# L0's last three blocks: the product of their heads and both state input products made block by block, and GpSimd's later fills behind the scan's first product

## The chip, the cores and the metric

One Trainium2 chip, all 8 of its cores. Each core runs the same program on its own half of the queries of one of four batches. The metric is the device time of the slowest core in microseconds (us), median over runs.

## The reference, cut to what matters

Four layers in a row on x (4 batches, 512 tokens, 128 features). Only the first one, L0, matters here:

```python
residual = builder_state
x = _layernorm(builder_state, g1, beta1)
base_n = _layernorm(base_state, g1, beta1)
x = residual + _mha(x, base_n, W_qkv, b_qkv, W_o, b_o)
residual = x
xn = _layernorm(x, g2, beta2)
U = (xn @ W_in.T + b_in) @ Bmat
def step(s, u_t):
    s = jax.nn.silu(s @ A.T) + u_t
    return (s, s)
_, states = jax.lax.scan(step, jnp.zeros((builder_state.shape[0], S), U.dtype), U.transpose(1, 0, 2))
ssm_out = jnp.einsum('tbs,sh->bth', states, Cmat)
x = residual + ssm_out
mod = program_probs.mean(axis=1) @ W_prog.T + b_prog
return x + mod[:, None, :]
```

So attention and a residual add give x; x is normalised, goes through two products (W_in, then Bmat) and is the input U of a recurrence over the 512 tokens with a state of 64 numbers. After it come a second attention (L1), a causal one with an own MLP (L2), and a wide causal one (L3).

## The kernel before, in words

Tokens are handled in four blocks of 128 (`NB` = 4, `C` = 128). One core does all four blocks of L0, since the recurrence is serial; the last layers only for its own half.

**Order of work.** `make_plan` writes one list of steps, `plan`, and each engine then walks through that list and issues its share of every step, in order, with waits on semaphores: a count that rises when another engine is done. A step waits for *all* earlier work that the count stands for, not only for its own input. Two shared banks of PSUM, G0 and G1, hold most results that VectorE copies out; `g0_free` and `g1_free` count those copies.

**The prelude** ends with block 0: `back` (product of the heads with W_o), then `state_input(0, 1)`: `ln` (statistics on VectorE, the power -0.5 on GpSimd, line 949), `norm` (VectorE, line 1463), `turn` (transpose on TensorE, line 998, scaled copy to `normedT` on VectorE, line 1501), `u1` (times W_in, copied by ScalarE for block 0, by VectorE otherwise, line 1420), `u2` (times Bmat with 64 rows of weights, copied by VectorE to the lower half of `states_and_inputs`, line 1669) and `prebias`, an add on VectorE (line 1475). The call `merge` lays beside it norm, turn and the query projection of blocks 1 to 3, whose result is cut into three bfloat16 parts on VectorE (`split3`), stored to DRAM and loaded back in another layout (`L_queries<-parts_dram`) through SP's queue; TensorE's `max` products of L0 read them from step 34 on.

**The scan** is 511 steps, t = 1 to 511. Step t is one fp32 product of the state column t-1 (TensorE, written as two matmuls of one column) and one Silu by ScalarE into column t (line 1380). Behind each product stand products of constants that only keep TensorE busy (`WARM`: 512 and 128 columns; where the step has TensorE work of its own only `WARM_LESS`: 256). Everything else is put between the steps: the lists `first` and `chunk` give the order of the work, and the table `STEPS["main"]` gives, entry by entry, the step t behind which each piece stands. At t = 1, 129, 257 and 385 the scan also waits on `g0_free`.

**Around the change** `STEPS["main"]` puts the last `attendedT` of L0 (block 3) at step 107; then `back` for blocks 1 to 3 in one and `ln` at 111, `norm` at 116, `turn` at 120, `u1` at 124, `u2` and `prebias` at 128 (each one for all three blocks, that is 384 columns), and the two halves of `state_out` of block 0 at 133 and 134. In the attention of L1 the first `max` of block 1 stands at step 280. `u2` asserts that its step is at most `first` x 128.

**GpSimd** (from line 905) sets 15 tiles to constants (`FILLS`): four at the very start, three behind the power of `ln` number 1, and the last eight (keys and values of L1, L2 and L3) behind that of `ln` number 3, which is block 0's own one in `state_input(0, 1)`. The powers of later `ln`s stand behind the fills in the same queue. `y_ready` counts the scan's products.

Of the kernel before, what the change touches and what calls it, by code (L numbers as in the profile page):

```python
# [36 lines left out]
NB = T // C  # L37
# [114 lines left out]
class Step:  # L152


    def __init__(self, kind, args, n):
# [6 lines left out]
    "main": [34, 36, 38, 41, 44, 46, 47, 50, 52, 57, 57, 59, 59, 62, 65, 65, 68, 71, 71, 71, 71, 71, 71, 75, 78, 79,  # L162
# [6 lines left out]
    "context": [198, 206, 215, 220, 224, 233, 238, 241, 242],  # L169
# [24 lines left out]
def make_plan():  # L194
# [147 lines left out]
    def u2(first, n):  # L342
        assert now[0] <= first * C
        add("u2", first, n, g0=1)

    def state_input(first, n):
        return norm("x", first, n) + [None, turn("u", "x", first, n), None,
                                      lambda: add("u1", first, n, needs["turned", "u", first], g1=1), None,
                                      lambda: u2(first, n), later("prebias", "L0bprog", "x", first, n, xd=1)]

    def negate(layer, b, half=None):
# [193 lines left out]
    def second(b, by="dve"):  # L545
# [5 lines left out]
        def probs():  # L551
# [10 lines left out]
               after=[values_2x_left, operand_3])] + \  # L562
        [x for b in range(1, NB) for x in products(L0, b)[:-2]] + [back(L0, 1, rest), None] + state_input(1, rest)

# [88 lines left out]
def build(nc, x_dram, ctx_dram, select_dram, consts_dram, ones_dram, params_dram, out_dram):  # L653
# [9 lines left out]
    with ctx:  # L663
# [224 lines left out]
        def _(pool):  # L888
# [54 lines left out]
            for st in plan:  # L943
                if st.kind == "ln":
# [6 lines left out]
                    if st.ln in (1, 3):  # L951
                        pool.wait_ge(rstd_ready, st.ln + 1)
                        for name in FILLS[EARLY:EARLY + 3] if st.ln == 1 else FILLS[EARLY + 3:]:
                            fill(name)
                            pool.wait_ge(fills, filled(name))
# [851 lines left out]
```

## Time and profile before

| | us |
|---|---|
| time, median of 3 runs | 484.57 (484.47 to 487.14) |
| the profiled execution: its own time | 486.35 |
| its span on the slowest core (core 1) | 484.5 |
| spans of the eight cores | 477.3 to 484.5 |
| TensorE busy, matmuls | 453.0 (93%) |
| VectorE busy | 192.8 (40%) |
| ScalarE busy | 156.5 (32%) |
| GpSimd busy | 29.3 (6%) |

The span runs from a core's first instruction to its last; the time also has what lies around it. TensorE's busy time holds the constant products, so its share says nothing of a bound. The granted clock is 1.00 at 2.4 GHz and 0.50 at 1.2 GHz. Rows of a timeline are: start, duration, engine and line, operation, out<-in, and in brackets the idle time of that engine before it with what ended it. Rows of groups end with: busy time, mean ns of one, and the idle time before them.

### The profile page before, as it was taken

What the parts mean: (1) busy time and instruction counts of PE and PEld (TensorE: products, weight loads), DVE (VectorE), ACT (ScalarE), POOL (GpSimd) and SP (SyncE); (2) the same over time, 40 slices, a digit from 0 to 9 for tenths busy, and PEclk for the clock granted to TensorE, in tenths of its full rate; (3) what the DMA queues carried; (4) which work ended last, traced back from release to release, by engine and by line L of the source; (5) the groups of instructions that cost most, each with busy time, mean ns of one, the idle gap of its engine ahead of it and who ended that gap; (6) DMA issues with size and microseconds to landing.
All of it is one profiled execution on the core that took longest, in us unless ns stands there. A gap on an engine that the chain in (4) does not pass through costs nothing.

```text
span 484.5 us, 9684 instructions; the slowest of 8 cores (477.3 to 484.5 us)
## 1 busy us (share of the span) xinstructions
PE 453.0 (93%) x3839; PEld 252.8 (52%) x3839; DVE 192.8 (40%) x573; ACT 156.5 (32%) x635; POOL 29.3 (6%) x61
## 2 busy tenths in 40 slices
PE   7889999999999999999999999999977789789996
PEld 2534556554444554556555545554644444348785
DVE  4740456133221211421352642254374684452622
ACT  3323236222323323272322238323542015134120
POOL 4073000000000000000000000000001000000000
PEclk9989999999999999699999999999999999999999
DMA  8903001200100001000022100011000100000000
GB/s 216 288 17 98 1 1 37 47 3 2 33 1 1 0 1 34 1 1 1 2 50 51 32 1 1 2 34 34 1 0 2 34 1 1 1 1 1 1 7 5
DMA packets 22032, 12.71 MB, mean 26 GB/s; under 512 B 18446, under 2 KB 21470, under 8 KB 21726
## 3 DMA queue, kind: packets, MB, share of 16 engines
q1 hardware_dynamic: 21700, 11.83, 9.2%
q8 instruction: 31, 0.51, 0.4%
q10 hardware_dynamic: 288, 0.27, 0.3%
q14 instruction: 13, 0.11, 0.1%
HBM read 9.11 MB, written 2.98 MB: 25 GB/s over the span
## 4 chain that ended last, share of the span: by engine, by line
PE 78%; DVE 9%; DMA 5%; issue 4%; ACT 2%; POOL 1%; SPq 1%; DVEq 0%; POOLq 0%
PE bank L965 75%; DMA parts_dram<-parts 2%; DVE negmax L1594 2%; PE bank L1220 1%; POOL rstd L949 1%; DMA context<-in_context 1%; DMA L2S_queries<-parts_dram 1%; DVE stats L1449 1%; DMA L2S_keys<-parts_dram 1%; DMA L_queries<-parts_dram 1%; PE bank L998 1%; ACT probs L1359 1%; PE bank L1235 1%; DVE normed L1463 1%; ACT L1380 1%
## 5 line engine op out<-in xcount | busy, mean ns | idle before, releaser
L965 PE MATMUL bank<-warm_columns,warm_weights 128*128 128x512 bf16 (+2 forms) x1023 | 247.4, 313 | 2.6 <-POOL warm_columns L901 1.2
L965 PEld LDWEIGHTS bank<-states_and_inputs,params 128*65 128x65 f32 x1022 | 102.2, 138 | 132.1 <-ACT states_and_inputs L1380 122.5
L1380 ACT ACTIVATE states_and_inputs<-bank 64x1 f32<-64x1 f32 x511 | 83.9, 164 | 202.0 <-PE bank L965 202.0
L965 PE MATMUL bank<-states_and_inputs,params 128*65 128x1 f32 x1022 | 141.2, 207 | 1.2 <-DVE states_and_inputs L1669 0.7
L965 PEld LDWEIGHTS bank<-warm_columns,warm_weights 128*128 128x128 bf16 x1023 | 90.7, 114 | 14.5 <-issue 7.6
L1594 DVE TENSOR_REDUCE negmax<-bank 128x2 f32<-128x320 f32 (+4 forms) x100 | 53.8, 549 | 72.3 <-PE bank L965 71.8
L1359 ACT ACTIVATE probs<-bank 128x512 f32<-128x512 f32 x56 | 32.6, 596 | 30.3 <-PE bank L965 29.5
L949 POOL TENSOR_TENSOR rstd<-rstd 128x1 f32<-128x1 f32 (+2 forms) x19 | 11.3, 592 | 349.7 <-DVE rstd L1454 349.7
L965 PE MATMUL bank<-L_keys,L_queries 96*128 96x160 bf16 (+2 forms) x96 | 24.9, 330 | 1.3 <-DMA L_queries<-parts_dram 0.9
L965 PE MATMUL bank<-L_queries,L_keys 102*128 102x128 bf16 (+4 forms) x224 | 23.3, 244 | 1.4 <-DVE L_queries L1549 0.8
L965 PEld LDWEIGHTS bank<-L_queries,L_keys 102*128 102x128 bf16 (+4 forms) x224 | 17.5, 125 | 8.4 <-DVE L_queries L1549 2.2
L965 PE MATMUL bank<-consts 128*128 128x512 bf16 (+3 forms) x56 | 18.3, 326 | 0.0
L1610 DVE COPY attended<-bank 128x512 f32<-128x512 f32 (+1 forms) x10 | 5.8, 585 | 26.4 <-PE bank L965 26.4
L1420 DVE TENSOR_SCALAR L_keys<-bank,params 64x160 f32<-64x160 f32 x16 | 6.1, 383 | 24.4 <-PE bank L965 24.3
L1549 DVE CAST L_queries<-bank 3x512 bf16<-3x512 f32 (+1 forms) x14 | 9.7, 696 | 12.7 <-PE bank L965 12.7
L1627 DVE RECIPROCAL reciprocals<-bank 128x16 f32<-128x16 f32 (+2 forms) x20 | 4.4, 218 | 23.9 <-PE bank L965 13.2
L965 PEld LDWEIGHTS bank<-L_keys,L_queries 96*128 96x128 bf16 (+1 forms) x96 | 10.8, 128 | 4.5 <-DMA L_queries<-parts_dram 1.1
L965 PE MATMUL bank<-L2S_keys,L2S_queries 96*128 96x512 bf16 x24 | 9.2, 386 | 3.4 <-DMA L2S_keys<-parts_dram 1.8
L1660 DVE TENSOR_TENSOR residual<-bank,residual 128x128 f32<-128x128 f32 (+1 forms) x10 | 3.2, 318 | 21.4 <-PE bank L965 21.4
L965 PE MATMUL bank<-consts,negmax_parts 128*6 128x128 bf16 (+2 forms) x98 | 9.4, 222 | 0.5 <-issue 0.3
L965 PE MATMUL bank<-parts,places 128*96 128x128 bf16 (+1 forms) x120 | 7.9, 223 | 2.0 <-issue 1.1
L965 PE MATMUL bank<-L2S_queries,L2S_keys 102*128 102x128 bf16 x96 | 9.3, 219 | 0.5 <-DVE L2S_queries L1549 0.3
(177 smaller groups left out, 412.0 us busy)
## 6 DMA issues: line engine op xcount, KB each, us to landing
params<-in_params SPq DMA_DIRECT2D x1, 2125.0 KB, 18.4
parts_dram<-parts SPq DMA_DIRECT2D x9, 192.0 KB, 2.3
params<-in_params SPq DMA_DIRECT2D x1, 1670.0 KB, 15.4
L2S_keys<-parts_dram SPq DMA_DIRECT2D x8, 96.0 KB
consts<-in_consts SPq DMA_DIRECT2D x1, 672.0 KB, 19.3
parts_dram<-parts SPq DMA_DIRECT2D x1, 576.0 KB, 3.2
L_queries<-parts_dram SPq DMA_DIRECT2D x2, 288.0 KB
L_queries<-parts_dram SPq DMA_DIRECT2D x6, 96.0 KB
```

The costliest lines, as they stand in the source:

```text
L949: nc.gpsimd.tensor_tensor(RS[0:p, 1, at:at + n], RS[0:p, 0, at:at + n], RS[0:p, 2, at:at + n], ALU.pow).then_inc(rstd_ready, 1)
L965: return nc.tensor.matmul(out, lhsT, rhs, start=start, stop=stop, skip_group_check=True)
L998: ins = nc.tensor.transpose(G0[:, b * C:(b + 1) * C], rows, ident())
L1220: ins = nc.tensor.transpose(G0[:, p * 128:(p + 1) * 128], OS[side][:, p * C:(p + 1) * C], ident())
L1235: nc.tensor.transpose(G1[:, 0:C], CTK[:, side, :], ident()).then_inc(g1_full, 1)
L1359: nc.scalar.activation(out, SBK[st.u % 2][:, 0:w], ACT.Exp).then_inc(p_ready, 1)
L1380: nc.scalar.activation(ZU[0:S, t:t + 1], SCAN[0:S, t:t + 1], ACT.Silu).then_inc(silu_ready, 1)
L1420: return nc.vector.tensor_scalar(out, in_, scale, bias, ALU.mult, ALU.add)
L1449: ins = nc.vector.bn_stats(ST[0:p, at + b, :], src[0:p, first + b, :])
L1549: nc.vector.tensor_copy(*negmax_rows(st)).then_inc(g0_free if st.args[-1] else g1_free, 1)
L1594: nc.vector.tensor_reduce(NMX[:, slot, h0:h0 + n_h], MB[i][:, 0:n_h * n].rearrange("p (h n) -> p h n", h=n_h), AXX, ALU.max, negate=True). ...
L1610: nc.vector.tensor_copy(OS[side][:, 0:n], OB[i][:, 0:n]).then_inc(o_free, 1)
```

## The change

Three edits. `first` calls `back` three times with one block each, and `state_inputs` instead of `state_input` for blocks 1 to 3. The new function keeps norm and turn for all three together and makes `u1` and `u2` for each block alone, with `prebias` behind block 1's. `STEPS["main"]` gets a step for each piece: `back` 108, 110, 112; `ln` 112; `norm` 115; `turn` 120; `u1` and `u2` of block 1 at 122 and 125; `prebias` 126; those of block 2 at 127 and 129; those of block 3 at 130 and 132. The steps up to 107 and from 133 on are the same (in the diff the rest of the table is only laid out anew, and is cut here). GpSimd waits for the scan's first product ahead of the last eight fills.

```diff
--- before.py
+++ after.py
@@ -160,12 +160,13 @@
 
 STEPS = {
     "main": [34, 36, 38, 41, 44, 46, 47, 50, 52, 57, 57, 59, 59, 62, 65, 65, 68, 71, 71, 71, 71, 71, 71, 75, 78, 79,
-        82, 85, 86, 90, 94, 95, 97, 99, 101, 105, 107, 111, 111, 116, 120, 124, 128, 128, 133, 134, 137, 139, 140,
...
+        82, 85, 86, 90, 94, 95, 97, 99, 101, 105, 107, 108, 110, 112, 112, 115, 120, 122, 125, 126, 127, 129, 130,
+        132, 133, 134, 137, 139, 140, 156, 158, 160, 162, 164, 166, 171, 178, 178, 181, 184, 256, 259, 262, 264, 264,
...
     "context": [198, 206, 215, 220, 224, 233, 238, 241, 242],
     "tile": [385, 388, 391, 394, 398, 401, 403, 406, 407, 413, 415, 435, 435, 435, 439, 440, 441, 442, 443, 446, 448,
         450, 450, 455, 456, 458, 467, 484, 486, 489, 491, 493, 495, 498, 500, 501, 504, 507],
@@ -347,6 +348,14 @@
         return norm("x", first, n) + [None, turn("u", "x", first, n), None,
                                       lambda: add("u1", first, n, needs["turned", "u", first], g1=1), None,
                                       lambda: u2(first, n), later("prebias", "L0bprog", "x", first, n, xd=1)]
+
+    def state_inputs(first, n):
+        items = norm("x", first, n) + [None, turn("u", "x", first, n), None]
+        for b in range(first, first + n):
+            items += [lambda b=b: add("u1", b, 1, needs["turned", "u", first], g1=1), None, lambda b=b: u2(b, 1)]
+            if b == first:
+                items.append(later("prebias", "L0bprog", "x", first, n, xd=1))
+        return items
 
     def negate(layer, b, half=None):
         add("negmax", layer, needs["batch", layer.name, b] % SLOTS, half, nm=1)
@@ -560,7 +569,7 @@
         [burst(*[(L0, b) for b in range(1, NB)], before=[values_1],
                between=[warm_between, values_1_left, warm_between, keys_1, warm_between, values_2x, keys_2x],
                after=[values_2x_left, operand_3])] + \
-        [x for b in range(1, NB) for x in products(L0, b)[:-2]] + [back(L0, 1, rest), None] + state_input(1, rest)
+        [x for b in range(1, NB) for x in products(L0, b)[:-2]] + [back(L0, b, 1) for b in range(1, NB)] + [None] + state_inputs(1, rest)
 
     JOINED = burst((L1, NB - 2), (L2S, 0), before=[lambda: values3(2)])
     def to_maxima(b):
@@ -950,6 +959,8 @@
                                             ALU.pow).then_inc(rstd_ready, 1)
                     if st.ln in (1, 3):
                         pool.wait_ge(rstd_ready, st.ln + 1)
+                        if st.ln == 3:
+                            pool.wait_ge(y_ready, 1)
                         for name in FILLS[EARLY:EARLY + 3] if st.ln == 1 else FILLS[EARLY + 3:]:
                             fill(name)
                             pool.wait_ge(fills, filled(name))
```

## Rows read from the trace of the kernel before

**Rows 1.** The page's costliest groups: the Silu of the scan's steps

```profile
L1380 ACT ACTIVATE states_and_inputs<-bank 64x1 f32<-64x1 f32 x511 | 83.9, 164 | 202.0 <-PE bank L965 202.0
```

**Rows 2.** Timeline of core 1 ahead of the scan and at its start

```profile
26.96 1.27 DVE L1463 TENSOR_SCALAR normed<-residual,mean_var,rstd 128x128 f32<-128x128 f32 x1 [0.67 <-POOL rstd L949]
26.99 1.17 POOL L901 MEMSET L_keys<- 96x1280 f32 x1
...
28.29 0.33 PE L998 MATMUL bank<-params,normed 128*128 128x128 f32 x1 [2.39 <-DVE normed L1463]
...
33.37 0.16 ACT L1380 ACTIVATE states_and_inputs<-bank 64x1 f32<-64x1 f32 x1 [1.92 <-PE bank L965]
...
37.67 3.51 POOL L901 MEMSET L2S_keys<- 96x4096 f32 x1
```

**Rows 3.** Groups of VectorE instructions, shapes apart: the norm in the tail

```profile
L1463 DVE TENSOR_SCALAR normed_own<-residual_own,mean_var,rstd 128x128 f32<-128x128 f32 x6 | 2.1, 346 | 2.9 <-POOL rstd L949 2.9
```

**Rows 4.** Window: length; PE, PEld, DVE, ACT, POOL busy; clock; DMA

```profile
29.40:32.80 3.40, 3.40 (x10) 1.32 (x10) 0.29 (x1) 1.65 (x2) 3.23 (x4) 0.50 0.00 0
```

**Rows 5.** Timeline of core 4 ahead of the scan and at its start

```profile
25.92 1.27 DVE L1463 TENSOR_SCALAR normed<-residual,mean_var,rstd 128x128 f32<-128x128 f32 x1 [0.67 <-POOL rstd L949]
...
29.36 0.43 PE L965 MATMUL bank<-L_attended,params 128*64 128x128 f32 x2
...
29.72 0.91 PE L965 MATMUL bank<-normedT,params 128*128 128x384 f32 x2
29.83 0.29 DVE L1669 COPY states_and_inputs<-bank 64x128 f32<-64x128 f32 x1 [1.81 <-PE bank L965]
...
30.73 0.16 ACT L1380 ACTIVATE states_and_inputs<-bank 64x1 f32<-64x1 f32 x1 [0.40 <-PE bank L965]
```

**Rows 6.** Timeline of core 1, steps 108 to 134 of the scan

```profile
99.26 0.28 PE L965 MATMUL bank<-states_and_inputs,params 128*65 128x1 f32 x2
99.29 0.35 DVE L1420 TENSOR_SCALAR attendedT<-bank,params 128x128 f32<-128x128 f32 x1 [0.42 <-PE bank L1235]
...
99.57 0.16 ACT L1380 ACTIVATE states_and_inputs<-bank 64x1 f32<-64x1 f32 x1 [0.37 <-PE bank L965]
...
102.03 0.16 ACT L1380 ACTIVATE states_and_inputs<-bank 64x1 f32<-64x1 f32 x1 [0.70 <-PE bank L965]
...
105.97 0.28 PE L965 MATMUL bank<-states_and_inputs,params 128*65 128x1 f32 x2
...
106.75 0.68 DVE L1501 TENSOR_SCALAR normedT<-bank,params 128x384 f32<-128x384 f32 x1 [0.85 <-PE bank L998]
...
109.25 0.16 ACT L1380 ACTIVATE states_and_inputs<-bank 64x1 f32<-64x1 f32 x1 [0.68 <-PE bank L965]
...
111.77 0.56 DVE L1669 COPY states_and_inputs<-bank 64x384 f32<-64x384 f32 x1 [1.96 <-PE bank L965]
...
112.70 0.16 ACT L1380 ACTIVATE states_and_inputs<-bank 64x1 f32<-64x1 f32 x1 [1.69 <-PE bank L965]
...
115.36 0.16 ACT L1380 ACTIVATE states_and_inputs<-bank 64x1 f32<-64x1 f32 x1 [0.37 <-PE bank L965]
```

**Rows 7.** Timeline of TensorE, core 1, in the tail: two idle times

```profile
375.79 0.33 PE L998 MATMUL bank<-params,normed 128*128 128x128 f32 x1 [1.36 <-DVE normed L1463]
...
387.44 0.39 PE L965 MATMUL bank<-L2S_keys,L2S_queries 96*128 96x512 bf16 x1 [1.84 <-DMA L2S_keys<-parts_dram]
```

**Rows 8.** Window of core 1 behind the second of them

```profile
388.00:392.00 4.00, 2.87 (x13) 0.67 (x12) 4.00 (x7) 0.00 (x0) 0.00 (x0) 1.00 0.00 0
```

**Rows 9.** Window of core 1: L0's query loads end

```profile
47.00:48.00 1.00, 1.00 (x9) 0.41 (x9) 0.00 (x0) 0.33 (x2) 0.00 (x0) 1.00 0.24 78
```

**Rows 10.** Timeline of VectorE, core 1: first use of these queries

```profile
51.26 0.66 DVE L1594 TENSOR_REDUCE negmax<-bank 128x3 f32<-128x480 f32 x1 [14.18 <-PE bank L965]
```

**Rows 11.** Spans and mean granted clock of two cores

```profile
core 2: 481.8 us, clock 0.982
core 3: 478.5 us, clock 0.996
```

10 rows, old and new, of the table STEPS are left out of this document.

## The prediction, made before the changed kernel was run

> **What bounds the kernel now.** I read the page's list of costly groups first. The Silu of the scan's steps runs 511 times for 83.9 us and ScalarE sat idle for 202.0 us before it, waiting on TensorE [rows 1]: product, Silu, next product is one serial chain, these two shares alone 286 us. Whatever TensorE does between two products is free until the next product comes late. So two things count: when the scan starts, and which steps are longer than the regular one.
>
> Next the timeline ahead of the scan. The reader is to see that `normed` of block 0 took 1.27 us on VectorE, beginning at 26.96, while GpSimd's first later fill began at 26.99 and TensorE sat idle 2.39 us for it [rows 2]. The same operation takes 0.346 us as mean of six where GpSimd is quiet [rows 3]. Then the granted clock: core 1 had it at 0.50, the 1.2 GHz level, from 29.4 to 32.8 [rows 4], just behind that idle time. Core 4 has the same 1.27 us, but no drop: its first Silu is at 30.73, 4.81 us after `normed` began [rows 5]; core 1 needs 33.37 - 26.96 = 6.41 [rows 2]. By the same windows of the other cores, six of the eight dropped there.
>
> Last the timeline of the steps 107 to 134. A regular step has a Silu that waited 0.37 us and runs 0.16: 0.53 us from step to step. The reader looks for larger idle times before a Silu [rows 6].
>
> **The change part by part.**
>
> *The wait ahead of the fills.* The eight later fills begin at 26.99 and the last one at 37.67 runs 3.51, so they end at 41.18: 14.2 us of GpSimd [rows 2]. Behind the new wait they start when the scan's first product is done, some 6 us later now. `normed` then has GpSimd quiet: 1.27 - 0.35 = **0.92 us** off the path, in every core. That lies wholly on the path, since the transpose, both state products and the scan hang on it in a row. What is queued behind the wait on GpSimd is only the fills and then the rstd of blocks 1 to 3, wanted at step 112, over 59 us after the scan's start (112 x 0.53); the fills end at step 28 or so. The first of their users (the L1 values of the burst at step 71) comes far behind.
>
> *The clock.* TensorE's idle time falls from 2.39 to 2.39 - 0.92 = 1.47 us. The trace has idle times of that size in the tail: 1.36 us, also for a `normed`, and 1.84 us for a transfer [rows 7]; the clock behind the longer one stood at 1.00, the 2.4 GHz level [rows 8], and no core dropped behind the shorter one. I therefore take it that the clock stays. That gives what separates the two cores: 6.41 - 4.81 = **1.60 us**. Bounds: 0 (it falls all the same) and 1.60 (a core that had not dropped gains 0, but such a core is not the slowest).
> The Trainium skill (TensorE: Matmul & The Clock Gate, "What's actually happening") says that the clock depends on how busy the engine was recently and that what is watched runs free of the kernel, so that the point differs from run to run. The trace agrees as far as six of eight cores dropped at the same place. By the rule alone an idle time of 1.47 us could still be caught in some core, which is the first rival.
>
> *Back, block by block.* Before: six products at step 111, Silu behind them waits 0.70 instead of 0.37 [rows 6]: 0.33 lost. After: two products each at steps 108, 110 and 112. One pair in a step is free: the Silu at 115.36 follows the step with the first pair of `state_out` and waited 0.37 [rows 6]. But `back` waits for all of `attendedT`, and the last one, issued at step 107, is copied by VectorE until 99.29 + 0.35 = 99.64, while step 108 starts at 99.26 [rows 6]. From the end of a copy to the next Silu it is 0.37 with nothing between (the copy of `u2` ended at 111.77 + 0.56 = 112.33, Silu at 112.70), and a pair between adds at most 0.36 (29.36 to 29.72 [rows 5]), and I put its least at 0.21, an estimate from 0.43 of which half overlaps what follows. So Silu 109 comes at 100.22 to 100.37 instead of 99.57 + 0.53 = 100.10: 0.12 to 0.27 lost, I take 0.17. Three short adds on VectorE replace one long, beside the scan.
>
> *u1, block by block.* Before: the two products of 384 columns at step 124: 0.68 against 0.37 [rows 6], 0.31 lost. After: pairs at 122, 127, 130. The turn of all three blocks stays whole at step 120, and its `normedT` ends at 106.75 + 0.68 = 107.43, with step 120 at 105.97 [rows 6]. Step 122 starts at 107.03, so its pair waits for that copy: Silu 123 at 108.01 to 108.16 instead of 105.97 + 3 x 0.53 + 0.31 = 107.87. 0.14 to 0.29 lost, I take 0.20. The other two pairs come steps later: free.
>
> *u2, block by block.* Before: at step 128, one step ahead of the step that reads it, so that products and a copy of 0.56 stood in the chain: 1.69 against 0.37 [rows 6], 1.32 lost. After: block 1's at step 125, four steps (2.1 us) early, which hides the pair and a copy of 0.29 [rows 5]. Blocks 2 and 3 at 129 and 132. A pair of `u2` with 64 rows of weights needs 0.36 and seems to start later in its step than others: 0 to 0.12 lost at each of steps 125 and 129, I take 0.12. The one at 132 is one step ahead of `state_out` at 133, which waits for its copy: pair begins 0.14 to 0.34 into the step, copy starts 0.47 later (29.36 to 29.83) and runs 0.29, then 0.37 and a pair to the next Silu. With the later start this is 1.10 + 0.37 + 0.36 = 1.83 after step 132 begins, where 1.37 is regular: 0.46; with the earlier start and 0.21 it is 0.11. I take 0.36. Six more entries of the plan bring no other wait: steps from 133 on keep their numbers.
>
> Steps 107 to 134: gain 0.33 + 0.31 + 1.32 = 1.96, loss 0.17 + 0.20 + 0.24 + 0.36 = 0.97, net **0.99 us** (0.62 to 1.59).
>
> *VectorE beside the moved fills.* The cuts of L0's queries for blocks 1 to 3 run in the first 4 us of the scan, now as before beside fills, only beside the first ones instead of the later. Their loads end by 47.8 (transfer share 0.24 in 47 to 48 [rows 9]), and the first use is the `negmax` at 51.26 [rows 10], its product some 0.5 us earlier: some 3 us of cover. I charge nothing. If the cover went, see the third rival.
>
> **Sum.** 0.92 + 1.60 + 0.99 = 3.51 us. Made against the profiled execution (486.35 us, with 1.85 around its span of 484.5): 482.8. That execution lies 1.78 above the median shown, so on the median's scale 484.57 - 3.51 = **481.1 us**, 0.7% less. A measurement of this kernel can tell about 1% from no change.
>
> **The rivals.**
> 1. *The clock still falls ahead of the scan* in the slowest core. For: six of eight cores did. Against: two idle times as long without a drop. It keeps 0.92 + 0.99: 482.7 us. 14%.
> 2. *The low stretch behind step 280 stays away.* In the profile three cores lost the clock in the scan after waiting for L1's queries at step 280; cores 2 and 3, with scan starts 0.24 apart, ended at 481.8 and 478.5 [rows 11], so it costs 3.3. If no core has it, 481.1 - 3.3 = 477.8 us. For: cores will start closer together. Against: nothing in the change touches that transfer. 12%.
> 3. *The moved fills hold up the cuts of L0's queries* (slower). If VectorE's cuts wait for one memset after another, from 1.17 us (the first) to 3.51 (the last) [rows 2], the stored parts can come 1.17 + 3.51 = 4.7 us late; from 3 us on, step 34 waits, up to 1.7 us, and a wait of TensorE inside the scan is what preceded the low clock in rival 2: 3.3 more. 481.1 + 5.0 = 486.1 us. Against: the cuts already ran beside fills. 5%.
> The Trainium skill (SBUF: State Buffer, "SBUF: two separate sides") says that GpSimd and a VectorE copy in its two-port form lock each other out for whole instructions. The trace agrees at `normed`, which ended 0.07 us after the first memset did (28.23 and 28.16 [rows 2]). By it the cuts wait anew at each memset.
> 4. *The split brings nothing*: each of the three new waits costs its upper bound and the two-pair steps are not free, 0.99 is gone: 482.1 us. 7%.
>
> **How the numbers follow.** The forecast has 62%, the rivals 14, 12, 5 and 7. The range for 8 in 10 takes in rivals 1 and 4 whole, and half of rival 2: 478.3 to 484.0. Faster by over 1% means below 479.7: rival 2 and the forecast's low edge, 0.15. Slower by over 1% (above 489.4) needs rival 3 with a second low stretch: 0.02. Within 1%: 0.83.
>
> **What would show it.** `normed` ahead of the scan at 0.35 us with the fills behind the first product; first Silu 4.81 - 0.92 = 3.9 us after `normed` begins, clock 1.00 throughout; Silu to Silu over steps 107 to 134 about 1 us shorter, idle times of 0.5 to 0.8 before the Silus of 109, 123 and 134 and none of 1.69 at 129. Wrong would be: a stretch at 0.50 ahead of the scan, a wait at step 34 or 129, or a slowest core that is set by something behind step 280.

## The result, and the profile after

The changed kernel took 483.81 us (median of 20 runs, 481.76 to 485.96) against 485.38 (20 runs, 482.11 to 487.65): ratio 0.9963, 95% interval 0.9945 to 0.998, by that ratio some 1.8 us less (1.0 to 2.7; the medians differ by 1.57). The forecast was 3.51 us less. Its profiled execution (481.76 us, span 480.0) was the shortest of its 20, while that of the kernel before was longer than the median, so the two traces, compared as wholes, show more gain than there is. I compare them stage by stage, in all eight cores. The lines of the file have moved by 9 or 11: the Silu is now L1391, `normed` L1474, the products' helper L976, the fills L910, the store of `parts` L875.

*Ahead of the scan* (timeline of core 6, the slowest):

```profile
26.22 0.34 DVE L1474 TENSOR_SCALAR normed<-residual,mean_var,rstd 128x128 f32<-128x128 f32 x1 [0.67 <-POOL rstd L958]
...
26.62 0.33 PE L1009 MATMUL bank<-params,normed 128*128 128x128 f32 x1 [1.46 <-DVE normed L1474]
...
29.84 0.23 PE L976 MATMUL bank<-states_and_inputs,params 128*65 128x1 f32 x2
...
30.11 0.17 ACT L1391 ACTIVATE states_and_inputs<-bank 64x1 f32<-64x1 f32 x1 [0.40 <-PE bank L976]
30.19 1.17 POOL L910 MEMSET L_keys<- 96x1280 f32 x1 [4.01 <-PE bank L976]
```

`normed` fell from 1.27 us [rows 2, 5] to 0.34. TensorE is idle for 1.46 us, forecast 1.47. The first fill waits for the first product of the scan. The first Silu comes 30.11 - 26.22 = 3.89 us behind `normed`'s start. It is 3.89 in every one of the eight cores, and none has the clock at 0.50 there. Before, two cores had 4.82 and six 6.09 to 6.41.

*Steps 107 to 135* (timeline of ScalarE, core 6; the idle time in brackets is to be compared with the regular 0.37):

```profile
93.05 0.16 ACT L1391 ACTIVATE states_and_inputs<-bank 64x1 f32<-64x1 f32 x1 [0.53 <-PE bank L976]
...
104.57 0.17 ACT L1391 ACTIVATE states_and_inputs<-bank 64x1 f32<-64x1 f32 x1 [0.56 <-PE bank L976]
...
107.99 0.16 ACT L1391 ACTIVATE states_and_inputs<-bank 64x1 f32<-64x1 f32 x1 [0.43 <-PE bank L976]
...
111.24 0.16 ACT L1391 ACTIVATE states_and_inputs<-bank 64x1 f32<-64x1 f32 x1 [0.63 <-PE bank L976]
```

The long wait of 1.69 at step 129 [rows 6] is now 0.43. The stretch from Silu 107 to Silu 135 went from 16.83 to 16.06 us (within 0.03 in all cores): 0.77 less.

*What is new* stands 22 steps later (core 6, SP's queue and TensorE at step 156, the first scores of L1):

```profile
116.05 0.36 SPq L875 DMA_DIRECT2D parts_dram<-parts  x1
119.42 1.50 SPq L884 DMA_DIRECT2D L_queries<-parts_dram  x2
...
123.75 0.34 PE L976 MATMUL bank<-L_keys,L_queries 96*128 96x320 bf16 x1 [0.73 <-DMA L_queries<-parts_dram]
...
124.24 0.16 ACT L1391 ACTIVATE states_and_inputs<-bank 64x1 f32<-64x1 f32 x1 [1.15 <-PE bank L976]
```

A load waits for the store ahead of it, so the time from one issue to the next is the store's: 3.37 us. The product came before the loaded queries, TensorE stood still for 0.73 us, and the Silu of step 157 came late. All eight cores have this wait (Silu to Silu 1.05 to 1.55 us for 0.53); before, none had. Behind it comes the low clock (windows of core 6: length; busy time of PE, PEld, DVE, ACT, POOL; granted clock; DMA share, GB/s):

```profile
125.00:132.00 7.00, 7.00 (x45) 4.02 (x44) 2.46 (x5) 1.72 (x11) 0.00 (x0) 0.50 0.00 0
```

Five cores had the 1.2 GHz level there for 6.8 to 10.2 us, and steps 135 to 257 took 67.2 to 68.4 us in them instead of 65.2.

The kernel before had its own wait of that kind at step 280 (core 1):

```profile
187.05 0.36 SPq L866 DMA_DIRECT2D parts_dram<-parts  x1
190.13 1.49 SPq L875 DMA_DIRECT2D L_queries<-parts_dram  x2
194.37 0.31 PE L965 MATMUL bank<-L_keys,L_queries 96*128 96x320 bf16 x1 [0.86 <-DMA L_queries<-parts_dram]
...
198.00:204.00 6.00, 6.00 (x39) 3.43 (x39) 2.55 (x6) 1.48 (x9) 0.00 (x0) 0.50 0.00 0
```

All eight cores had it, three of them with the low clock behind it. After, it is left in two. So the wait has moved from step 280 to step 156. The last store of this kind, in the tail (the 12th), grew too: 3.8 to 4.1 us in six cores and 2.3 in two (before: 2.3 in six, 3.5 and 4.1 in two).

Added up by stages, as means of the eight cores in the two profiled executions (us):

| stage | before | after | |
|---|---|---|---|
| start of `normed` to first Silu | 5.90 | 3.89 | -2.01 |
| Silu 1 to 107 | 65.64 | 65.63 | -0.01 |
| 107 to 135 | 16.84 | 16.07 | -0.77 |
| 135 to 257 | 65.24 | 66.94 | +1.70 |
| 257 to 385 | 80.83 | 79.69 | -1.14 |
| 385 to 511 | 81.21 | 81.37 | +0.16 |
| behind the last Silu | 137.61 | 138.77 | +1.16 |
| span | 479.64 | 478.69 | -0.95 |

The two parts that were changed give 2.78 us in the mean core. Where nothing was edited, the stage of step 280 gives 1.14, and the stage of step 156 and the tail take 2.86.

### The profile page after: what moved, and what is told of

It reads as the page before. It is cut to its first block, busy times and chain, and to the rows that moved or that the text cites. A ratio compares the mean times of both kernels' runs of the same rounds, so it can differ in the third digit from the quotient of the medians.

```text
span 480.0 us, 9703 instructions; the slowest of 8 cores (476.8 to 480.0 us)
## 1 busy us (share of the span) xinstructions
PE 450.1 (94%) x3841; PEld 253.1 (53%) x3841; DVE 193.9 (40%) x579; ACT 156.5 (33%) x635; POOL 29.2 (6%) x61
## 4 chain that ended last, share of the span: by engine, by line
PE 78%; DVE 8%; DMA 5%; issue 4%; ACT 2%; POOL 1%; SPq 1%; DVEq 0%; POOLq 0%
PE bank L976 75%; DMA parts_dram<-parts 2%; DVE negmax L1605 2%; PE bank L1231 1%; POOL rstd L958 1%; DVE stats L1460 1%; DMA L_queries<-parts_dram 1%; DMA context<-in_context 1%; PE bank L1009 1%; DMA L2S_queries<-parts_dram 1%; DMA L2S_keys<-parts_dram 1%; ACT probs L1370 1%; PE bank L1246 1%; ACT L1391 1%; PE bank L1315 0%
## 5 line engine op out<-in xcount | busy, mean ns | idle before, releaser
L976 PE MATMUL bank<-warm_columns,warm_weights 128*128 128x512 bf16 (+2 forms) x1017 | 245.1, 311 | 2.6 <-POOL warm_columns L910 1.2
L976 PEld LDWEIGHTS bank<-states_and_inputs,params 128*65 128x65 f32 x1022 | 102.3, 138 | 128.6 <-ACT states_and_inputs L1391 120.3
L1391 ACT ACTIVATE states_and_inputs<-bank 64x1 f32<-64x1 f32 x511 | 83.9, 164 | 199.4 <-PE bank L976 199.4
L976 PE MATMUL bank<-states_and_inputs,params 128*65 128x1 f32 x1022 | 141.2, 207 | 0.6 <-ACT states_and_inputs L1391 0.3
L976 PEld LDWEIGHTS bank<-warm_columns,warm_weights 128*128 128x128 bf16 x1017 | 90.3, 114 | 13.9 <-issue 6.5
L976 PE MATMUL bank<-L_keys,L_queries 96*128 96x160 bf16 (+2 forms) x96 | 25.1, 332 | 1.2 <-DMA L_queries<-parts_dram 0.7
L976 PE MATMUL bank<-L_queries,L_keys 102*128 102x128 bf16 (+4 forms) x224 | 23.3, 244 | 1.4 <-DVE L_queries L1560 0.8
L976 PEld LDWEIGHTS bank<-L_queries,L_keys 102*128 102x128 bf16 (+4 forms) x224 | 17.6, 125 | 8.4 <-DVE L_queries L1560 2.2
L976 PE MATMUL bank<-consts 128*128 128x512 bf16 (+3 forms) x56 | 18.3, 326 | 0.0
L976 PEld LDWEIGHTS bank<-L_keys,L_queries 96*128 96x128 bf16 (+1 forms) x96 | 10.8, 128 | 4.6 <-DMA L_queries<-parts_dram 1.1
L976 PE MATMUL bank<-L2S_keys,L2S_queries 96*128 96x512 bf16 x24 | 9.2, 386 | 3.4 <-DMA L2S_keys<-parts_dram 1.7
L1671 DVE TENSOR_TENSOR residual<-bank,residual 128x128 f32<-128x128 f32 x12 | 3.5, 292 | 19.4 <-PE bank L976 19.4
L976 PE MATMUL bank<-parts,places 128*96 128x128 bf16 (+1 forms) x120 | 7.9, 223 | 2.0 <-issue 1.1
L976 PE MATMUL bank<-L2S_queries,L2S_keys 102*128 102x128 bf16 x96 | 9.3, 219 | 0.5 <-DVE L2S_queries L1560 0.3
L976 PE MATMUL bank<-consts,negmax_parts 128*6 128x128 bf16 (+2 forms) x98 | 9.2, 218 | 0.6 <-issue 0.3
```

The source lines that it names most:

```text
L976: return nc.tensor.matmul(out, lhsT, rhs, start=start, stop=stop, skip_group_check=True)
L1391: nc.scalar.activation(ZU[0:S, t:t + 1], SCAN[0:S, t:t + 1], ACT.Silu).then_inc(silu_ready, 1)
```

## The experiments

The three series below ran on three chips, and each has its own runs of the kernel before: 487.12, 484.62 and 487.24 us. So kernels of different series are compared by their ratios to it.

**First series: the halves of the change, the new wait, the number of instructions.** Between two stores TensorE executes instructions, and these have to be fetched. The page of the profile has the queue for it (core 6, after):

```profile
q8 instruction: 31, 0.51, 0.5%
```

31 packets of 0.51/31 MB, 16.4 KB each. Their starts, in the packet records, moved: in the kernel before such a block begins 1.7 to 2.1 us behind the issue of the 4th store, when the last packets of the store have started or are about to (they start 1.8 to 1.9 us behind the issue; 2.2 to 2.4 us in all); in the kernel after 0.61 to 0.82 us behind it, and the store takes 3.26 to 3.76. Core 1 of after (store issued at 117.00) shows it by windows so narrow that a block stands alone:

```profile
117.00:117.80 0.80, 0.80 (x8) 0.32 (x7) 0.17 (x1) 0.30 (x2) 0.00 (x0) 1.00 0.00 0
117.80:117.84 0.04, 0.04 (x2) 0.04 (x3) 0.00 (x0) 0.00 (x0) 0.00 (x0) 1.00 1.76 410
...
118.50:119.00 0.50, 0.50 (x6) 0.22 (x4) 0.00 (x0) 0.16 (x1) 0.00 (x0) 1.00 0.43 101
119.00:119.50 0.50, 0.50 (x6) 0.21 (x5) 0.00 (x0) 0.16 (x1) 0.00 (x0) 1.00 0.08 11
119.50:120.00 0.50, 0.50 (x7) 0.21 (x7) 0.00 (x0) 0.16 (x1) 0.00 (x0) 1.00 0.05 11
```

A packet counts in the window in which it starts. 410 GB/s x 0.04 us is 16.4 KB: the block, ahead of the first packets of the store. It took 1.76 x 16 x 0.04 = 1.13 us. 2 us behind the issue the store has a remainder that about one of the 16 DMA engines works off (a share of 0.05 to 0.08; one is 0.06). In the kernel before nothing of the store starts later than 2 us behind the issue (120.17):

```profile
121.17:121.67 0.50, 0.50 (x6) 0.24 (x4) 0.00 (x0) 0.16 (x1) 0.00 (x0) 1.00 1.01 241
121.67:122.17 0.50, 0.50 (x6) 0.21 (x4) 0.00 (x0) 0.16 (x1) 0.00 (x0) 1.00 0.60 145
122.17:122.67 0.50, 0.50 (x7) 0.21 (x5) 0.00 (x0) 0.17 (x1) 0.00 (x0) 1.00 0.00 0
```

The block's position hangs on how many instructions TensorE has been given. The split adds 10, and all of them stand ahead of step 134: TensorE's records in the trace grow from 8044 to 8054, loads of weights and waits counted (of all engines' instructions, the page counts 9684 and 9703).

*The fills alone*: the kernel before, with the wait on GpSimd.

```diff
+                        if st.ln == 3:
+                            pool.wait_ge(y_ready, 1)
```

> The kernel before with the wait of GpSimd alone; L0's blocks stay together. Theory F (fetch): TensorE fetches its instructions in blocks of 16 KB through the transfer engines, and which transfer such a block meets depends on how many instructions TensorE has run; here that number is as before, so the fourth store of parts (L1's queries, block 0) takes 2.2 to 2.4 us as before, no core waits at step 156, and the waits of 0.1 to 0.9 us behind step 280 stay, with a low clock (0.50) behind them in some cores. normed 0.35 us, first Silu 3.9 us after it, no low clock ahead of the scan, steps 107 to 134 still 16.83 us. Time 0.5 to 0.6% below before (0.92 + 1.6 = 2.5 us). Rival C (closer starts): the wait at step 156 came because the cores now start their scans closer together and share memory; then step 156 waits 0.5 to 1.0 us here too and the time is at most 0.2% below before.

Ratio 0.994 (0.9911 to 0.9969). `normed` 0.35, first Silu 3.89 behind it in all cores, steps 107 to 135 still 16.85. The 4th store takes 2.2 to 2.4, there is no wait at 156, and the one at 280 stands in all eight cores (Silu 281 after 0.66 to 1.61 us, the low clock behind it in core 2, for 17.1 us). So these fills do what the forecast says and move no wait, and cores that start the scan closer together don't lose that wait.

*The split alone*: the kernel after, without that wait.

```diff
-                        if st.ln == 3:
-                            pool.wait_ge(y_ready, 1)
```

> The changed kernel without the wait of GpSimd: the fills are early again. Theory F: TensorE's instructions are those of the changed kernel, so the fourth store takes 3.3 us or more and step 156 waits 0.5 to 1.0 us in every core, with a low clock behind it in about half of them; the wait behind step 280 is gone in most. normed 1.27 us and a low clock ahead of the scan in most cores, as before. Steps 107 to 134 take 16.07 us. Time 0 to 0.2% below before. Rival C: starts are as far apart as before, so no wait at step 156; time 0.15 to 0.25% below before with the waits at 280 as they were.

Ratio 0.9979 (0.9954 to 1.0004). Steps 107 to 135 in 16.06 to 16.10, a block 0.71 to 0.79 behind the 4th store's issue, that store 3.06 to 3.61, the wait at 156 in all cores, none at 280. The split brings its 0.77 us, and moves the wait. The clock was forecast less well: it fell behind step 156 in one core, not in half of them, and ahead of the scan in three, not in most. The slowest core of this execution (core 7, 484.3 us) is not one of those three: its first Silu came 4.81 us behind `normed`'s start.

*The first scores of L1 three steps later* (159 for 156):

```diff
-        132, 133, 134, 137, 139, 140, 156, 158, 160, 162, 164, 166, 171, 178, 178, 181, 184, 256, 259, 262, 264, 264,
+        132, 133, 134, 137, 139, 140, 159, 161, 163, 165, 167, 169, 173, 178, 178, 181, 184, 256, 259, 262, 264, 264,
```

> The changed kernel with the first six maximum products of L1's block 0 three steps later (159, 161, ... 169, then 173 instead of 156 ... 166, 171). Theory L (the low clock behind step 156 is what eats the gain): three steps are 1.6 us, more than any wait seen there (1.0), so no core waits at step 159 and no core has a low clock between steps 156 and 175; steps 135 to 257 take 65.2 us in all cores instead of up to 68.4. Time 1.5 to 2.5 us (0.3 to 0.5%) below the changed kernel, 0.7 to 0.9% below before. Rival N (normal scatter): the slowest core is set by something else in each run, and taking this wait away moves the time by less than 0.5 us; ratio to before stays at 0.996.

Ratio 0.9905 (0.9871 to 0.9938). The 4th store still takes 3.3 to 3.8 us, but nobody waits for it, and steps 135 to 257 take 65.2 to 65.4 in all cores. What is left is in the tail: in core 0 the 12th store took 4.08 us (373.58 to 377.66), TensorE then waited and lost the clock:

```profile
381.96 0.39 PE L976 MATMUL bank<-L2S_keys,L2S_queries 96*128 96x512 bf16 x1 [1.83 <-DMA L2S_keys<-parts_dram]
...
386.00:392.00 6.00, 5.92 (x21) 2.79 (x20) 4.66 (x11) 0.00 (x0) 0.00 (x0) 0.64 0.00 0
```

*The kernel after with 40 more TensorE instructions ahead of the scan* (waits on what has long come: they add nothing but their number).

```diff
+                    for _ in range(40):
+                        pe.wait_ge(par_in[group("ident")], 16)
+                    if what == "u" and first == 0:
+                        for _ in range(40):
+                            pe.wait_ge(par_in[group("ident")], 16)
```

> The changed kernel with 80 more waits on TensorE that are already met (40 instructions, in its idle times at 7 us and at 26 us). Nothing else is moved. Theory F: ten instructions are one step of the scan, so each 16 KB block is fetched four steps (2.1 us) earlier: at about 115.7 instead of 117.8 us in core 1, ahead of the fourth store instead of inside it. The store then takes 2.2 us, step 156 waits in no core and no low clock follows it. Time as with the later maxima, 0.3 to 0.5% below the changed kernel, unless another store meets a block instead (then the wait moves to step 280 or 385). Rival D (the new order itself makes the parts late on VectorE): the wait at step 156 stays at 0.5 to 1.0 us, since the order is the same.

479.27 us, ratio 0.9841 (0.9804 to 0.9877), though the added waits cost 0.28 us (first Silu 4.17 behind `normed`). That is more than the 0.3 to 0.5% below the kernel after that was expected. The added waits make TensorE's idle time 1.77 us in all eight cores; in one of them the low clock follows, and its first Silu comes at 5.71. The block now starts 1.0 to 1.5 us ahead of the store's issue; stores 4, 5, 11 and 12 all take 2.2 to 2.3 us. No wait at 156 is left, a short one at 280 in two cores.

**Second series: the number alone, without and with the change.** In the first n scan steps the unused product of 512 columns is made as two of 256, which adds two instructions a step and no time:

```diff
-        add("scan", t, WARM, after_burst)
+        add("scan", t, (256, 256, 128) if t <= 20 else WARM, after_burst)
```

*The kernel before with 20 more (n = 10):*

> The kernel before with the constant products of steps 1 to 10 of the scan in three pieces (256, 256, 128 columns) instead of two (512, 128): same columns, 20 more instructions of TensorE, nothing moved. Theory F (fetch): each 16 KB block comes two steps (1.06 us) earlier, so the block that came 1.7 to 2.0 us behind the issue of the fourth store now comes 0.7 to 1.0 us behind it, inside it: that store takes 3.1 us or more instead of 2.2, and step 156 waits 0.2 to 0.8 us in every core, although this kernel has the order of before. The fifth store loses its meeting: 2.2 to 2.4 us, and the waits behind step 280 mostly go. Rival D (the order of the changed kernel makes the wait): none at step 156, those at 280 as before.

Ratio 0.9932 (0.991 to 0.9954). A partial miss: the block begins 0.15 to 0.78 us behind the issue, the store takes 2.56 to 3.13, not 3.1 everywhere, and only cores 2 and 5 wait at 156. The waits at 280 are nearly gone.

*The kernel before with 50 more (n = 25):*

> The kernel before with the constant products of steps 1 to 25 in three pieces: 50 more instructions, which gives TensorE from step 133 on the same count as the changed kernel with 40 more. Theory F: stores four, five and twelve all take 2.2 to 2.4 us, no wait at 156, waits at 280 under 0.3 us; the time falls by 0.6 to 1.0% (3 to 5 us) below before though not one line of the change is in it. normed 1.27 us and the low clock ahead of the scan stay, steps 107 to 134 stay at 16.83 us. Rival G (the gain of the changed kernel with more instructions is the change's own, now undisturbed): this kernel is within 0.3% of before.

481.30 us, ratio 0.9935 (0.9911 to 0.996). Block 1.3 us ahead of the issue, stores 2.2, no wait at 156 or 280 in any core. Nothing of the change is in this kernel, and its gain is no smaller than the change's (0.9963).

*The kernel after with 40 more (n = 20):*

> The changed kernel with the constant products of steps 1 to 20 in three pieces, 40 more instructions, in place of the met waits of the earlier run. Theory F: the same stores as there (2.2 to 2.3 us), no wait at 156, no low clock in the scan; first Silu 3.89 us after normed begins in every core, instead of 4.17, as no instruction is added ahead of the scan. Time 1.5 to 1.8% below before. Against the kernel before with 50 more (the same meetings), it is lower by what the change itself does: 0.92 + 0.77 = 1.7 us, and up to 1.6 more for the low clock ahead of the scan, 0.4 to 0.7%. Rival G: the difference between the two is 1.3% or more.

478.34 us, ratio 0.9876 (0.985 to 0.9903); all eight cores have a mean clock of 1.000 and spans of 474.2 to 475.8. In core 1 (store issued at 116.11) the block stands alone ahead of the store, and the load follows 2.22 us behind the issue:

```profile
114.60:115.10 0.50, 0.50 (x6) 0.24 (x4) 0.43 (x3) 0.13 (x2) 0.00 (x0) 1.00 0.13 33
...
116.11 0.36 SPq L875 DMA_DIRECT2D parts_dram<-parts  x1
118.33 1.50 SPq L884 DMA_DIRECT2D L_queries<-parts_dram  x2
```

(33 GB/s x 0.5 us = 16.5 KB.) The 1.24% are less than the 1.5 to 1.8 expected. Against the kernel before with 50 more, in the same series and with blocks in nearly the same places, the change is worth 481.30 - 478.34 = 2.96 us, 0.61%, within the 0.4 to 0.7 expected.

*The same with several waits cut at once*: blocks 2 and 3 of the state input later (142 to 151), `u1` of block 1 at 123, the first scores of L1 and of L2S up to two steps later (the diff is cut).

```diff
-        for b in range(first, first + n):
+        for b in range(first, first + 1):
...
-    "context": [198, 206, 215, 220, 224, 233, 238, 241, 242],
-    "tile": [385, 388, 391, 394, 398, 401, 403, 406, 407, 413, 415, 435, 435, 435, 439, 440, 441, 442, 443, 446, 448,
+    "context": [142, 145, 148, 151, 198, 206, 215, 220, 224, 233, 238, 241, 242],
+    "tile": [387, 389, 391, 394, 398, 401, 403, 406, 407, 413, 415, 435, 435, 435, 439, 440, 441, 442, 443, 446, 448,
```

> The changed kernel with 40 more instructions as above, and: u1 of block 1 at step 123 instead of 122; u1 and u2 of blocks 2 and 3 at 142, 145, 148, 151; the maximum products of L1's block 0 from 158, of its block 1 from 282, and the first two of L2S at 387 and 389. Theory: the losses at Silus 123 (0.19) and 134 (0.26) go, the pairs of u2 cost 0.17 each wherever they stand: steps 107 to 134 take 15.3 us instead of 16.07, and 0.34 comes back behind them; the later maxima take away the waits behind 280 and 385. In all 0.45 to 0.8 us below the kernel with 40 more alone, which is at the edge of what five rounds can tell. Rival: the steps have no cover at 142 to 151 and the split brings nothing.

480.82 us, ratio 0.9927 (0.9901 to 0.9952): worse than without. The trace (core 6) names the place. The eight scores from step 280 on, squeezed between 282 and 294, follow one another in successive steps at the end; each then waits for VectorE's maximum of the one before:

```profile
195.53 0.31 PE L979 MATMUL bank<-L_keys,L_queries 96*128 96x320 bf16 x1 [0.19 <-DVE negmax L1608]
...
196.42 0.31 PE L979 MATMUL bank<-L_keys,L_queries 96*128 96x320 bf16 x1 [0.39 <-DVE negmax L1608]
...
200.00:202.00 2.00, 2.00 (x10) 1.18 (x9) 0.70 (x1) 1.45 (x2) 0.00 (x0) 0.50 0.00 0
```

Five of the eight cores lost the clock during these steps or right behind them. The edit itself made a new wait. Steps 107 to 135 took 15.28 in it.

**Third series: crossed.** Ten instructions are what separates TensorE's count before and after. So they were given to the kernel before (first five steps, as above), and taken from the kernel after (the unused product of 128 columns left out in the first five steps; nothing reads it):

```diff
-        add("scan", t, WARM, after_burst)
+        add("scan", t, (512,) if t <= 5 else WARM, after_burst)
```

> The kernel before, with 10 more TensorE instructions: in the first 5 scan steps the constant product of 512 columns is made as two of 256. Nothing of the change is in it, only the number of its added instructions. Theory M (what moved the wait from step 280 to step 156 is the number of instructions on TensorE, which shifts the 16 KB instruction blocks against the stores of parts): as in the kernel after, a block falls 0.6 to 0.8 us behind the 4th store's issue, that store takes 3.0 us or more in all cores, Silu 157 starts 0.9 us or more after Silu 156, and the wait at step 280 is gone in most cores. Rival N (the block-by-block products or the moved fills do it): store 4 takes 2.2 to 2.4, no wait at 156, the wait at 280 stands in all cores. The rest stays as before: normed 1.27, steps 107 to 135 in 16.83. Median within 1% of the kernel before in either case.

> The kernel after, with 10 fewer TensorE instructions: in the first 5 scan steps the constant product of 128 columns is left out (a product whose result nothing reads). All of the change is in it, only the number of instructions is that of the kernel before from step 133 on. Theory M: the block falls 1.7 us or more behind the 4th store's issue, store 4 takes 2.2 to 2.5, no wait at step 156, and the wait at step 280 is back in most cores (Silu 281 starts 0.65 us or more after Silu 280). Rival N: as in the kernel after, store 4 takes 3.2 or more and Silu 157 comes 1.0 to 1.5 us after Silu 156. Steps 107 to 135 in 16.07 and first Silu 3.89 us behind the start of normed in both. If dropping these products lowers the clock in the first steps, the first 10 Silus show it.

| kernel | TensorE instructions added ahead of step 134 | block behind issue of store 4, us | store 4, us | cores waiting at 156 | at 280 |
|---|---|---|---|---|---|
| before | 0 | 1.7 to 2.1 | 2.2 to 2.4 | 0 | 8 |
| after less 10 | 0 | 1.7 to 2.4 | 2.2 to 2.4 | 0 | 8 |
| before and 10 | +10 | 0.6 to 0.8 | 3.4 to 3.8 | 8 | 4, under 0.3 us |
| after | +10 | 0.6 to 0.8 | 3.3 to 3.8 | 8 | 2 |
| before and 50 | +50 | -1.3 to -1.4 | 2.2 | 0 | 0 |
| after and 40 | +50 | -1.2 to -1.4 | 2.2 | 0 | 3, under 0.2 us |

The two kernels change places. The kernel before with ten more instructions has after's wait (core 1):

```profile
119.00 0.36 SPq L866 DMA_DIRECT2D parts_dram<-parts  x1
122.67 1.50 SPq L875 DMA_DIRECT2D L_queries<-parts_dram  x2
```

and the kernel after with ten fewer has before's (core 1; load 2.23 us behind the store, then the wait at step 280):

```profile
116.57 0.36 SPq L875 DMA_DIRECT2D parts_dram<-parts  x1
118.80 1.50 SPq L884 DMA_DIRECT2D L_queries<-parts_dram  x2
...
190.38 0.31 PE L976 MATMUL bank<-L_keys,L_queries 96*128 96x320 bf16 x1 [0.55 <-DMA L_queries<-parts_dram]
```

The long 12th store goes the same way: 3.7 to 4.1 us in seven cores of before and 10, over 3 us in two cores of after less 10. The rival, that the split or the fills move the wait by themselves, falls.

What the move costs is another question. Ratios to the kernel before: 1.0008 (0.9974 to 1.0043) for before and 10; 0.9942 (0.9912 to 0.9971) for after less 10, whose first Silu still comes 3.89 behind `normed`, against 0.9963 (0.9945 to 0.998) for after. So ten instructions cost 0.08 and 0.21%, and neither is clear of the noise. In the profiled executions, as means of the eight cores, steps 135 to 257 and the tail behind the last Silu took 65.24 and 137.61 us before, 66.49 and 139.92 with ten more; 66.94 and 138.77 after, 65.26 and 137.93 with ten fewer. The stage from 257 to 385 gives back 1.1 and 0.9 of that. The traces show the cost, one execution each; the times alone do not.

*The kernel after with 70 more (n = 35):*

> The kernel after with 70 more TensorE instructions for the 40 of the best kernel so far (35 first scan steps with the product of 512 columns in two halves). Theory M: what counts is only that no block falls on a store whose landing is waited for. Blocks of the first part come some 1.6 us earlier than with 40: 2.8 to 3.2 us ahead of the 4th store's issue, so that store takes 2.2; the stores behind it move by the same. 478.3 as with shift 40, within 0.5, with all clocks of the scan at 1.0; if 40 was merely a lucky run, 481 to 483 as the kernel after.

479.29 us, ratio 0.9855 (0.9822 to 0.9888). The time is near the forecast; the position was not: the block stayed 0.8 to 1.5 us ahead of the store (those before it and behind it moved by 2.2 and 1.6 us in core 1). How far one block moves is not proportional to the instructions added; why, stays open.

*The same, with blocks 2 and 3 later and the scores left where they were:*

> The kernel after with 70 more TensorE instructions (35 first scan steps with the product of 512 columns in two halves) and with the products of blocks 2 and 3 taken out of steps 127 to 132 and put at steps 142, 145, 148 and 151; the first product of block 1 at 123 for 122. Of the last combined kernel the later maxima of L1 and L2S are not kept. From its trace: steps 107 to 135 in 15.28 (after 16.07), steps 135 to 257 in 65.2 + 0.35; with the maxima of block 1 of L1 at 280, 282, ... none follows the other in the next step, so no 0.39 us waits of TensorE for VectorE and no low clock there: steps 257 to 385 in 79.6. So 0.44 us less than the kernel with shift 40, which had 478.34: 477.9. Where store 4 meets a block (a block 0 to 1 us behind its issue) a wait at step 156 would show and take it all back: 479 or more. Below 477.5 no theory gives it.

478.78 us, ratio 0.9847 (0.9818 to 0.9877). Steps 107 to 135 in 15.28, 135 to 257 in 65.55 for 65.2: the expected 0.44 in the trace, and 0.51 between the medians of this and the last kernel. That is less than such a comparison can tell. In two cores of each a wait at step 385 stands (1.3 to 1.8 us from Silu to Silu, where most cores have 0.64), with stores of 3.8 to 4.4 us at 250. It is not new, as two cores of the kernel after have it too (1.13 and 1.33).

## Why the prediction missed

**Right, and in its size.** `normed` 1.27 to 0.35 and its 0.92 us; the idle time of 1.47 us (1.46) with no low clock behind it in any core; the first Silu 3.9 us behind `normed`. These came as forecast in all eight cores of each of the eight kernels that have the wait on GpSimd and nothing added ahead of the scan. With 1.77 us of idle time one core of eight did lose its clock. And the prediction's own witness, 1.84 us in the tail with the clock at 1.00 behind it [rows 7, 8], was one case: the same wait of 1.83 us in the kernel with the later scores was followed by the low clock. The step held, on thinner ground than it was given. The wait on GpSimd held up nothing: rivals 1, 3 and 4 did not come.

**Two mis-sized terms.** Steps 107 to 134: 0.99 forecast, 0.77 measured. The gains 0.33, 0.31 and 1.32 came as 0.34, 0.31 and 1.25; step 129 keeps 0.07 of its wait. The losses at 109 and 123 came as 0.18 and 0.19 (0.17 and 0.20). But each pair of `u2` costs 0.17, not 0.12, and the end, `u2` at 132 and `state_out` at 133, 0.17 + 0.26 = 0.43, not 0.36. So 1.90 - 1.14 = 0.76, and 0.2 of the missing time. (By its own upper costs the low bound of this term is 1.96 - 1.26 = 0.70, not 0.62; what was measured lies above either.)

The clock ahead of the scan: 1.60 forecast, with the argument that a core that had not dropped "is not the slowest". In the kernel before the mean core gained 2.01 us there, that is 0.92 and 1.09 of the clock, since two cores had not dropped and the others had lost less than core 1. And the argument does not always hold: in the kernel with the split alone the slowest core was one that had not dropped. By the kernels compared below, the term is worth some 1.1 to 1.3 us.

**The step that failed** is the sentence "Six more entries of the plan bring no other wait: steps from 133 on keep their numbers", and with it, in rival 2, "nothing in the change touches that transfer". The steps kept their numbers, but ten more instructions on TensorE moved the later blocks of its instructions, this one by some 1.1 us. It had come when the 4th store was nearly done, and now came at its start; by the shares of the narrow windows about one DMA engine then had the store's remainder to carry alone. That made the store one us longer, its loads late, and the product at step 156 wait, in every core. The same shift took the wait at step 280 away. So rival 2 happened (the wait at 280 went in six of eight cores, the low clock behind it in all), by a cause that I had excluded, but its gain of 1.14 us in the mean core went to the wait at 156 and the low clock behind it (1.70), and to the tail (1.16). The crossed pair shows the cause, since it moves the waits by ten instructions alone. None of the signs that the prediction named for being wrong lies at step 156.

That 483.81 us lies inside the range of 478.3 to 484.0 is luck. The range's upper end stood there for rivals 1 and 4, and neither came; the kernel was slowed by something that no rival priced.

The Trainium skill (Runtime: NRT & Kernel Launch, "Instruction fetch mechanics") says that an engine's instructions come in blocks of 16 KiB over a DMA queue of its own, with 256 in each, and that crossing such a boundary is mostly hidden. The trace agrees on the blocks (16.4 KB) and on TensorE, which was busy throughout in the windows around the block above (0.80 of 0.80 us, 0.50 of 0.50). What the block costs here is paid by another transfer: 2.2 us become 3.3 to 3.8.

**The sum again.** With blocks and stores apart the change is worth 2.96 us (before and 50 against after and 40), and with the positions of the kernel before (after less 10) 0.58% (0.29 to 0.88%), 2.8 us, against 3.51. Of the 2.96, 0.92 and 0.77 are seen. The other 1.3 stand against the 1.60 of the clock ahead of the scan; that they fall short because the slowest of eight cores is not always one that had lost it is a reading that one trace supports, and no experiment tested it. In the change as made some 1 us of that worth was lost (2.8 less 1.8; the two intervals overlap, and the traces above are what shows the loss). How much of it at step 156 and how much in the tail is settled only in part: with the first removed, the ratio went from 0.9963 to 0.9905, in different series.

## What to carry to other kernels

Before judging a small change, compare in every core the durations of the transfers that somebody waits for, also far behind the edit: an edit that adds instructions to the engine with the most of them moves all its later instruction blocks against the stores. Test it by adding the same number of instructions that do nothing to the kernel before, and by taking them from the kernel after. And where scores wait for a store with less than 1 us to spare, move either of them: here 50 instructions that do nothing were worth 0.65% on the kernel before. The four versions of the kernel after with 40 or 70 more instructions (without the one of 480.82 us) have ratios of 0.9841 to 0.9876 with overlapping intervals; which of them is best is not told by these runs.

## What the runs showed of the hardware that I had not expected

A block of 16.4 KB of TensorE's instructions takes 0.9 to 1.6 us. What it does to a store of 192 KB that takes 2.2 us alone depends on where it starts, measured from the store's issue (stores 4, 5, 11 and 12 of all kernels here, all cores):

| start of the block, us | store, us |
|---|---|
| 0.3 or more ahead | 2.2 to 2.5 |
| 0 to 0.3 behind | 2.4 to 3.2 |
| 0.6 to 0.9 behind | 3.0 to 4.0 |
| 1.1 to 1.3 behind | 3.5 to 4.1 |
| 1.6 to 2.4 behind | 4th store: 2.2 to 2.4 (24 cases); 11th and 12th: 3.7 to 4.3 (33), once 2.5 |

Up to 1.3 us, the later the block starts, the longer the store. In the last row the same distance costs nothing at one store and up to 2 us at another; why, is open.

Short waits in the scan cost more by the clock than by themselves: in the kernel after 0.5 to 1.0 us of waiting at step 156 was followed in five of eight cores by 6.8 to 10.2 us at 0.50, which took another 1.3 to 2.2 us. With such waits in all eight cores it was three cores in the kernel before with ten more, and one with the split alone. An idle time of 1.46 us ahead of the scan was followed by none in any core of eight kernels, one of 1.77 in one core of eight, one of 2.39 in three to six of eight. The Trainium skill (TensorE: Matmul & The Clock Gate, "What's actually happening") has the clock hang on how busy the engine was recently, on a watch that runs free of the kernel; the trace agrees in that the same wait lowers the clock in some cores and not in others. It shows in the spread of the times too: 481.76 to 485.96 us for the kernel after, 477.56 to 479.25 for the one with 40 more instructions, where no core lost its clock in the profiled execution.
